# Attention scores from stacked rounded parts and rests, in a two-layer cross-attention and mixture-of-experts kernel

## The edit

The scores of two heads take one product instead of parts of three. After the projection of a group, the rounded parts and rests of the queries and of the keys are written to DRAM (`qk_d`) and read back stacked on 96 partitions: rounded, rest, rounded for the queries (`QX`) and rounded, rounded, rest for the keys (`KX`, two heads on 32 rows, block-diagonal). One product over 96 rows then sums the three terms, for 256 columns; a unit has two of them. In the second layer the mask product is split into two of 256 columns.

The order within a group becomes normed rows, queries, keys, values. The routing moves from the output projection's bank `BO_` to the projections' bank `BK`, with its steps spread over more steps `s`, and the ranks are copied to `RK`. The norms of all but the first and the last group are applied by GpSimd instead of VectorE. The step list starts at -28 instead of -21.

```diff
-FIRST, LAST = -21, 146
+FIRST, LAST = -28, 147
+X0, Q0, K0, V0 = (0, 1), (2, 4), (5, 6), (8, 10)
...
+        qk_d = [nc.dram_tensor(n, (NG, 2, 256, 1024), F32, kind="Internal").ap() for n in ("qk_scr", "qk1_scr")]
...
-                    w.wait_ge(*v_q[L, g, 1])
-                    w.wait_ge(*d_k[b % 2][L, b, 7])
+                    w.wait_ge(*d_k[r][L, b // 2, 5])
+                    w.wait_ge(*d_q[r][L, b // 2, 2])
                     if i >= 3:
                         w.wait_ge(*a_p[L, i - 3])
-                    js = slice(j * 128, j * 128 + 128)
-                    kh, kl = (KX[:, b % 2, p, m, 4 * z:4 * z + 4, :].rearrange("p h k -> p (h k)") for p in range(2))
-                    ins = three(e, bank[:, :], (QR[:, g % 2, 0, m, js], QR[:, g % 2, 1, m, js]), (kh, kl), True, L == 0)
...
+                    js = slice((b % 2) * 128, (b % 2) * 128 + 128)
+                    for c in range(2):
+                        o, pk = bank[:, c * 256:(c + 1) * 256].rearrange("p (a k) -> p a k", a=2), 2 * (i % 4) + c
+                        ins = e.matmul(o, QX[0:96, r, pk, js], KX[0:96, r, pk, :, js], start=True, stop=L == 0)
+                        if L == 1:
+                            ins = e.matmul(o, IR[:, :], MK[:, g % 2, j:j + 1, :].to_broadcast([128, 2, 128]), start=False, stop=True)
...
                         if s == p.lt[t]:
-                            w.wait_ge(*v_xr[k])
-                            if (L, "lt", p.key, t) in before7:
-                                w.wait_ge(*before7[L, "lt", p.key, t])
+                            w.wait_ge(*ln2(*k))
+                            bank_free(w, L, "lt", p.key, t)
                             for j in range(p.lo, p.hi):
-                                ins = e.transpose(BO_[:, j * 128:(j + 1) * 128], xr(p.g)[:, 0, j, t * 128:(t + 1) * 128], ident)
+                                ins = e.transpose(BK[:, j * 128:(j + 1) * 128], xr(p.g)[:, 0, j, t * 128:(t + 1) * 128], ident)
...
+                    if s == p.e0 + 3 and g < NG - 1:
+                        w.wait_ge(*p_c.now)
+                        if g:
+                            w.wait_ge(*d_sc[(g - 1) % 2][L, g - 1, 0, 1, G - 1])
+                            w.wait_ge(*m_lt[L, g - 1, 0, 1])
+                        for j in range(G):
+                            ins = e.tensor_scalar(XR[:, 0, j, 0:D], X[:, g * G + j], mv[:, 1, j, 0:1], rs[:, 1, 1, j:j + 1], ALU.subtract, ALU.mult)
...
+        def sp_stack(e, w, L, h):
+
+            g, r, ns = h // 2, h % 2, slice((h % 2) * 256, (h % 2) * 256 + 256)
+            if h >= 2:
+                w.wait_ge(*m_s[L, 8 * (h - 2) + 7])
+            w.wait_ge(*d_qd[L, g])
+            for n in range(3):
+                src = qk_d[L][g, 0].rearrange("(c a) (z n) -> a z c n", c=8, z=2)[:, (0, 1, 0)[n], :, ns]
+                e.dma_start(QX[32 * n:32 * n + 32, r].bitcast(F32), src).then_inc(*d_q[r](L, h, n))
+            w.wait_ge(*d_kd[L, g])
+            w.wait_ge(*s_kz[L, r])
+            for n in range(6):
+                q, a = n // 2, n % 2
+                src = qk_d[L][g, 1].rearrange("(c b a) (z n) -> b a z c n", c=8, b=2, z=2)[a, :, (0, 0, 1)[q], :, ns]
+                e.dma_start(KX[32 * q + 16 * a:32 * q + 16 * a + 16, r, :, a, :].bitcast(F32), src).then_inc(*d_k[r](L, h, n))
...
-                if (b := bat(s, -8)) is not None:
...
-                    for h in range(8):
-                        hs = slice(16 * h, 16 * h + 16)
-                        e.dma_start(KX[hs, v, :, :, h, :].rearrange("p z m k -> p (z m) k").bitcast(F32),
-                                    KT[hs, g % 2, j].rearrange("p z m k -> p (z m) k").bitcast(F32)).then_inc(*d_k[v](L, b, h))
+                if (g := grp(s, Q0[1] + 1)) is not None:
+                    w.wait_ge(*v_q[L, g, 1])
+                    e.dma_start(qk_d[L][g, 0].rearrange("(m p) n -> p m n", m=2), U1[:, 2048:4096].rearrange("p (m n) -> p m n", m=2)).then_inc(*d_qd(L, g))
+                if (g := grp(s, K0[1] + 1)) is not None:
+                    w.wait_ge(*v_k[L, g, 1])
+                    e.dma_start(qk_d[L][g, 1].rearrange("(m p) n -> p m n", m=2), U1[:, 0:2048].rearrange("p (m n) -> p m n", m=2)).then_inc(*d_kd(L, g))
+                for n in range(2):
+                    if (g := grp(s, (8, 12)[n])) is not None:
+                        sp_stack(e, w, L, 2 * g + n)
```

More of the change, by code:

```diff
@@ L113, in __init__ @@
         self.e0 = 16 * g + 4 * hi + 8
-        self.lt = (self.e0 + 4, self.e0 + (6 if g < NG - 1 else 5))
-        self.e1 = self.e0 + (8 if g < NG - 2 else 7 if g < NG - 1 else 6)
-        self.d = (2, 4, 5) if g < NG - 2 else (1, 3, 4) if g < NG - 1 else (1, 2, 3)
+        late = g == NG - 1
+        self.lt = (self.e0 + 4, self.e0 + 5)
+        self.e1 = self.e0 + (6 if late else 7)
+        (self.max, self.index, self.sel, self.gates, self.exp, self.gates2, self.rk, self.rank, self.rows, self.scatter) = (
+            self.e1 + k for k in ((1, 1, 1, 1, 1, 2, 2, 3, 3, 3) if late else (1, 2, 3, 3, 4, 5, 4, 5, 6, 7)))
 PARTS = [Part(g, 0, G) for g in range(NG - 1)] + [Part(NG - 1, 0, G - 1), Part(NG - 1, G - 1, G)]
 NU = 4 * B
-FIRST, LAST = -21, 146
+FIRST, LAST = -28, 147
+X0, Q0, K0, V0 = (0, 1), (2, 4), (5, 6), (8, 10)
 def grp(s, k):
@@ L210, in program @@
         WS = XRf[:, 0:8 * D].rearrange("p (w t n) -> p w t n", w=4, t=2)
-        KT = U1[:, 0:4096].bitcast(F32R).rearrange("p (r b z m k) -> p r b z m k", r=2, b=G, z=2, m=2)
+        KT, QT = (U1[:, i * 2048:(i + 1) * 2048].bitcast(F32R).rearrange("p (m z n) -> p z m n", z=2, m=2) for i in range(2))
         LT = U2[:, 0:1024].rearrange("p (t n) -> p t n", t=2)
@@ L250, in program @@
         d_mi = mark("d_mi", range(NG), 16)
-        d_k = [mark(f"d_k{r}", [(L, b, h) for L, b in bats if b % 2 == r for h in range(8)], 16) for r in range(2)]
+        d_kd, d_qd = mark("d_kd", grps, 16), mark("d_qd", grps, 16)
+        halves = [(L, h) for L in LL for h in range(B // 2)]
+        d_k = [mark(f"d_k{r}", [k + (n,) for k in halves if k[1] % 2 == r for n in range(6)], 16) for r in range(2)]
+        d_q = [mark(f"d_q{r}", [k + (n,) for k in halves if k[1] % 2 == r for n in range(3)], 16) for r in range(2)]
         d_yl = [mark(f"d_yl{r}", [b for b in range(B) if b % 2 == r], 16) for r in range(2)]
@@ L313, in w_raw, with ln1, ln2, uses_bk @@
             return U1[:, n * 1024:n * 1024 + NFs[L] * D // 2]
-        def bank7(L):
+        def ln1(L, g):
+            return p_ln1[L, g] if g else v_ln1[L, g]
+        def ln2(L, *key):
+            return (p_xr if key[0] < NG - 1 else v_xr)[(L,) + key]
+        def uses_bk(L):
             out = []
             for s in range(FIRST, LAST):
[L319 to L324, removed]
+                for name, at, empty in (("xt", X0, v_xt), ("q", Q0, v_q), ("k", K0, v_k), ("v", V0, a_v)):
+                    for n in range(2):
+                        if (g := grp(s, at[n])) is not None:
+                            out.append(((name, g, n), empty[L, g, n]))
                 for p in PARTS:
@@ L327, in bank7, with bank_free @@
                         if s == p.lt[t]:
-                            out.append((("lt", p.key, t), a_lt, (L,) + p.key + (t,)))
+                            out.append((("lt", p.key, t), a_lt[(L,) + p.key + (t,)]))
                     if s == p.e1:
-                        out.append((("lg", p.key), v_lg, (L,) + p.key))
-                    if s == p.e1 + p.d[1]:
-                        out.append((("rk", p.key), v_pi, (L,) + p.key))
+                        out.append((("lg", p.key), v_lg[(L,) + p.key]))
+                    if s == p.rk:
+                        out.append((("rk", p.key), v_rk[(L,) + p.key]))
             return out
-        before7 = {}
+        before = {}
         for L in LL:
[L337 to L340, removed]
+            uses = uses_bk(L)
+            for (_, empty), (use, _) in zip(uses, uses[1:]):
+                before[(L,) + use] = empty
+        def bank_free(w, *use):
+            if use in before:
+                w.wait_ge(*before[use])
         def banks_out(w, L):
@@ L398, in pe_attention @@
                         w.wait_ge(*s_ir[0])
-                        ins = e.matmul(bank[:, :], IR[:, :], MK[:, g % 2, j:j + 1, :].to_broadcast([128, 4, 128]), start=False, stop=True)
-                    ins.then_inc(*m_s(L, i))
[L401 to L409, removed]
+                    js = slice((b % 2) * 128, (b % 2) * 128 + 128)
[4 more added lines that the diff above has]
+                            ins = e.matmul(o, IR[:, :], MK[:, g % 2, j:j + 1, :].to_broadcast([128, 2, 128]), start=False, stop=True)
+                    ins.then_inc(*m_s(L, i))
                 for t in range(2):
-                    if (g := grp(s, 6 + t)) is not None:
-                        w.wait_ge(*v_ln1[L, g])
-                        w.wait_ge(*(v_xt[L, g, 0] if t else v_k[L, g, 1]))
+                    if (g := grp(s, X0[t])) is not None:
```

(96 more changed lines are left out.)

158 lines of the change are left out of this document (71 added, 87 removed).

## What the kernel has to compute

```python
q, k, v = proj(layernorm(x), W_Q, b_Q), proj(ctx, W_K, b_K), proj(ctx, W_V, b_V)   # 16 heads of 16
scores = einsum('bhqd,bhkd->bhqk', q, k) / sqrt(16)       # second layer: mask and causal term subtracted
attn = softmax(scores, axis=-1)
out = einsum('bhqk,bhkd->bhqd', attn, v)                  # first layer: then @ W_O + b_O
x = x + tanh(g_xattn[L]) * out
h = layernorm(x)
logits = h @ router_w                                     # top 2 of 8 experts, gates from the logits
x = x + tanh(g_ffn[L]) * sum_of_the_two_experts(h)
```

## Baseline

| what | before |
|---|---|
| median of three executions | 1922.28 us (1920.34 to 1927.74) |
| the profiled execution: its own time, its span | 1924.63 us, 1922.8 us |
| TensorE busy, weight loads busy | 1699.8 us (88%), 1607.9 us (84%) |
| VectorE, ScalarE, GpSimd busy | 1211.2, 1195.6, 792.4 us |
| chain that ended last, TensorE's share | 80% |
| the scores' three products, mean of one (128x512) in 100 to 450 us | 517, 426, 430 ns |
| DMA packets, MB moved | 209514, 265.60 |

### One profiled run, no edit

One profiled execution on the slowest core, in us unless ns is written; L12 is line 12 of the kernel. 1 busy time (PEld: TensorE's weight loads), 2 busy tenths in 40 slices (PEclk: granted clock), 3 DMA queues, 4 the chain that ended last, 5 costly groups with the idle time before them and its releaser, 6 DMA issues.

```text
span 1922.8 us, 36389 instructions
## 1 busy us (share of the span) xinstructions
PE 1699.8 (88%) x12444; PEld 1607.9 (84%) x12444; DVE 1211.2 (63%) x2859; ACT 1195.6 (62%) x2795; POOL 792.4 (41%) x877
## 2 busy tenths in 40 slices
PE   4999999998399999999967999999996499999990
PEld 2898888897399999999965989888885499999990
DVE  3555556544477777777755676656745666666665
ACT  2775556654288888888844765655553377777760
POOL 2123332223356666666651123223213356666650
PEclk9998888988599999999988998988987699999995
DMA  2112221112477777788742222322121477777757
GB/s 90 47 48 63 61 55 51 45 39 77 124 218 227 235 232 230 224 232 236 228 134 62 62 63 75 83 67 78 44 51 56 143 231 236 232 228 231 234 183 270
DMA packets 209514, 265.60 MB, mean 138 GB/s; under 512 B 28224, under 2 KB 155460, under 8 KB 209200
## 3 DMA queue, kind: packets, MB, share of 16 engines
q1 hardware_dynamic: 189840, 222.36, 39.8%
q0 software_dynamic: 13632, 35.13, 5.0%
q10 hardware_dynamic: 5856, 5.77, 0.9%
HBM read 202.89 MB, written 45.69 MB: 129 GB/s over the span
## 4 chain that ended last, share of the span: by engine, by line
PE 80%; DVE 8%; DMA 3%; issue 3%; ACT 3%; POOL 2%; another core or an unknown queue 1%; SPq 1%; POOLq 0%; DVEq 0%; ACTq 0%
PE ps L363 19%; PE ps L365 19%; PE ps L364 19%; PE ps L484 10%; PE ps L383 6%; PE ps L494 2%; PE ps L465 2%; PE ps L399 1%; ACT U L555 1%; POOL xs_scr L1132 1%; DMA U<-ys_scr 1%; PE ps L415 1%; PE ps L458 1%; DVE X L1331 1%
## 5 line engine op out<-in xcount | busy, mean ns | idle before, releaser
L1035 POOL TENSOR_TENSOR KXR<-U,KXR 128x1024 fp32r<-128x1024 f32 (+1 forms) x156 | 334.6, 2145 | 305.3 <-ACT KXR L645 304.4
L363 PE MATMUL ps<-QR,KXR 128*128 128x256 f32 x1248 | 355.2, 285 | 8.2 <-DVE QR L1039 8.2
L364 PE MATMUL ps<-QR,KXR 128*128 128x256 f32 x1248 | 354.6, 284 | 0.0
L365 PE MATMUL ps<-QR,KXR 128*128 128x256 f32 x1248 | 354.2, 284 | 0.0
L645 ACT ACTIVATE KXR<-U 128x1024 fp32r<-128x1024 f32 (+1 forms) x312 | 287.7, 950 | 77.5 <-PE ps L365 63.7
L484 PEld LDWEIGHTS ps<-VA,U 128*128 128x128 f32 x2048 | 284.1, 208 | 17.9 <-issue 4.6
L555 ACT ACTIVATE U<-ps,mx 128x128 f32<-128x128 f32 x1024 | 293.7, 387 | 4.4 <-DVE mx L912 4.4
L484 PE MATMUL ps<-VA,U 128*128 128x17 f32 x2048 | 272.2, 266 | 5.8 <-DVE U L901 3.1
L363 PEld LDWEIGHTS ps<-QR,KXR 128*128 128x128 f32 x1248 | 238.5, 191 | 9.5 <-DVE QR L1039 9.5
L562 ACT ACTIVATE U<-ps 128x512 f32<-128x512 f32 x256 | 158.7, 621 | 136.6 <-PE ps L383 115.6
L364 PEld LDWEIGHTS ps<-QR,KXR 128*128 128x128 f32 x1248 | 238.6, 191 | 0.0
(11 more groups left out here) (190 smaller groups left out, 3948.7 us busy)
## 6 DMA issues: line engine op xcount, KB each, us to landing
U<-in_wpack SPq DMA_DIRECT2D x234, 512.0 KB
U<-xs_scr SPq DMA_DIRECT2D x78, 257.0 KB
U<-in_wpack SPq DMA_DIRECT2D x78, 256.0 KB
KXR<-U SPq DMA_DIRECT2D x512, 32.0 KB
U<-in_ctx_t SPq DMA_DIRECT2D x16, 512.0 KB, 3.9
U<-ys_scr SPq DMA_DIRECT2D x32, 256.0 KB, 3.0
U<-ys_scr SPq DMA_DIRECT2D x16, 512.0 KB, 10.2
XR<-in_L_ffn_b SPq DMA_DIRECT2D x39, 128.0 KB
```

Source lines behind the costliest of these rows:

```text
L363: e.matmul(o, wh, xh, start=first, stop=False)
L364: e.matmul(o, wh, xl, start=False, stop=False)
L365: return e.matmul(o, wl, xh, start=False, stop=done)
L1035: e.tensor_tensor(w_cols(L, WL, n), w_raw(L, n), hi, ALU.subtract).then_inc(*l_w[n](L, i))
```

## Measured

The kernel now needs 9.3% more time.

| what | before | after |
|---|---|---|
| median of ten runs each | 1928.45 us | 2108.18 us |
| ratio, 95% interval | | 1.0926, 1.0893 to 1.0959 |
| the profiled execution: its own time, its span | 1924.63, 1922.8 us | 2097.62, 2095.8 us |
| mean granted clock over the span | 0.909 | 0.828 |
| TensorE busy | 1699.8 us | 1711.1 us |

A forecast was written before the change was run, and what follows sets the result against it. TensorE was taken to set the pace in attention. From 1922 us, 138 for shorter scores and 10 for stalls went, 25 for starts and 10 for waits came: 1809 us; a partly better clock made it 1800 us, range 1725 to 1865.

The forecast's parts named there:

- the shorter score products: Attention scores: three 512-column products become two of 256, saving 0.47 us a unit over 256 units, about 138 us at clock 0.87.
- short stalls: Moving the routing out of the output projection's bank takes a few short stalls away, some 10 us.
- longer starts of the two layers: Ahead of each layer's first unit, one DRAM write and read in turn cost 12 us, about 25 us for both layers.
- new waits: Inside the attention stages, the first half's keys arrive barely four units after they are written; 10 us allowed.
- the round trip of queries and keys: Through DRAM, 2 MB written and 3 MB read per group; on the path only ahead of each layer's first unit.
- late stacks: Stacked loads late for every group, TensorE idle and its clock dropping; 12 us in 16 groups, about 2000 us; any slowdown 0.07.
- a falling clock: Case where only TensorE's clock falls, to about 0.75: the saving is eaten and the time stays near 1930 us.
- the norms fit on GpSimd: In the attention stage with routing, GpSimd is busy 105 of 336 us, so the moved norms fit there.
- a microsecond of TensorE work taken away is mostly a microsecond of the end: In attention, TensorE sets the pace until ScalarE or the loop from scores through exponential and transpose takes over.

## Review

### Why the prediction was wrong

The forecast was 1800 us (1725 to 1865): of 1922 us, 138 were to go with the shorter score products and 10 with short stalls, and 25 were to come for longer starts of the two layers and 10 for new waits. The kernel went from 1928 to 2108 us.

**The main cause of the measured loss** is two new waits of TensorE in the groups of four batches, for stacked keys that come back late from DRAM (85.4 us in all) and for normed rows ahead of the routing that GpSimd delivers late (65.6 us), and the half clock that follows a wait (0.50 from 258 to 270 us, behind waits of 3.2 and 8.8 us). With the later groups' DRAM traffic left out and that norm back on VectorE together, the changed kernel took 1948 us instead of 2108 (one run), 160 us of the 180 lost, though 27.6 us of waits for the rows were left. Alone the first brought 90 us (one run), the second 35: taking one wait away leaves the other or makes it longer. With all the traffic kept and only the wait for keys taken away, the wait for rows grew from 65.6 to 107.4 us, and 30 us were won. **The gain that was to outweigh this was mostly not there**: the shorter pass alone, in the kernel before, won 39 us and not 138, because the clock fell with it and TensorE stood still somewhat longer. Added up with the longer starts (31 us), these come to some 2080 us; what makes up the other 28 us was not told apart.

**That the round trip of queries and keys lies on the path only ahead of each layer's first unit, with 10 us of waits inside the stages,** is the first step that failed: inside the stages TensorE waited 61.8 us for keys. The forecast sized a load by one that landed in 3.9 us beside little other traffic. Now the keys' write (1 MB), 3 MB of loads, the next context, the next x and the routing's scatters meet in one stretch; the DMA engines are full for 24 us, and the loads land after 9.5 to 10.5 us, the unchanged context load after 8.8 instead of 3.9. The first half's keys are written five steps ahead of their use, 16 us at the old 3.2 us a step (413 us from the first to the last value product, over 128 units), while the write (5.3 us), the issue of six loads (2.95 us) and the last load's landing (10.5 us), as measured in the changed kernel, follow each other: 18.8 us. The prediction named late stacks as the way to the other side, at about 2000 us, and thought it unlikely; it named a falling clock too, but as another case, and here both came together.

**That the norms fit on GpSimd because it was busy only 105 of 336 us** failed too, because a busy share doesn't tell when an engine gets to its work. The norm of a group took 4.86 us instead of 4 x 0.41 us, stood in GpSimd's order behind scatters that the change issues later, and had to wait for them to land (in one group it began 7.07 us after GpSimd's last work, and 1.06 us after it with the traffic left out). The Trainium skill, in GPSIMD Engine Reference (its opening), puts VectorE at roughly twice GpSimd's speed for elementwise work; here it is three times (0.41 against 1.22 us for one 128x256 operation), and the measurement decides.

**That a microsecond of TensorE work taken away is mostly a microsecond of the end, 138 us at the granted 0.87,** is the step that failed in its mechanism. The size of the work was right (0.47 us a unit forecast, 0.45 measured at full clock); the term took the clock as given, and the clock fell when the work went. The shorter pass alone, in the kernel before, won 39 us (1885.5 against 1924.6 us): the granted clock of the last 96 and 100 us of the two stages was 0.69 and 0.65 instead of 0.86 and 0.91, that of the first stage's bulk 0.85 instead of 0.92. TensorE also stood still for 59 instead of 35 us there, so a part of the missing gain is waiting. In the changed kernel with the traffic left out and the norm on VectorE, the clock was 0.60 and 0.62 at the stages' ends while TensorE was busy 92 of 94 and of 95 us; in the first layer it had fallen behind a wait of 1.95 us and did not come back in 72 us without a gap, so waiting is not what kept it down. Adding two unneeded 512-column products over 128 rows to every unit of that kernel raised the clock to 0.99 and 0.97 in the bulk and 0.85 and 0.77 at the end, and the time was 1917 us, not the 2070 to 2095 us that a constant clock asks for; the waits that the added work filled account for some 38 us of that. The same two products in the last 24 units of each layer of the changed kernel raised the clock there from 0.65 to 0.87 and 0.89, over 96 rows it was 0.68 and 0.65, with TensorE standing still equally long in both runs. So in this kernel the clock was higher with wide products over all 128 rows among the narrow ones (transposes, 17-column value products) and their weight loads than without, and most of what was saved in columns was paid back in clock. What it is about these products that counts, their rows or their values, is open.

The Trainium skill, in TensorE: Matmul & The Clock Gate (Part 1), says that "the default state is throttled, and activity releases the throttle", and under HAM oscillation (how this bites in real kernels) that a wait for DMA can throttle it in every round. The second the trace bears out: behind the two waits between 252 and 265 us the clock was 0.50. The first it doesn't bear out for busy time: in the changed kernel with the traffic left out and the norm on VectorE, TensorE was busy 72.00 of 72.00 us from 392 to 464 us, and the clock stayed at 0.50.

**The 25 us for the longer starts** were right in size: the first value product starts at 68.7 instead of 59.1 us in the first layer, and in the second 552 instead of 530 us after the first experts begin, 31 us in all. **The 10 us of short stalls** that were to go with the routing's move to the projections' bank were not tested by themselves. The shared bank is not what cost the time, though: with it, but with the traffic left out, the norm on VectorE and the wide products added, the two stages took 787 us from the first value product to the last, where the kernel before took 834.

### What to carry to other kernels

Before work is taken off a busy TensorE, look at its granted clock: here it fell when wide products over 128 rows were taken away, and that slowed everything else on the engine. Measure the gain with that one edit alone. Size a new DMA path by what else is in flight where it lands, and compare write plus load with the time between write and use. Work moved to an engine with a low busy share can still come late: look at what stands before it in that engine's order and at whose landing it waits for.

### What the runs showed of the hardware

- TensorE, busy without a gap on narrow products and weight loads, stayed at half clock (0.50, 1.2 GHz) for 72 us. The stretch is from the changed kernel with the traffic left out and the norm on VectorE (PE busy, clock, DMA share, GB/s):

```profile
392.00:464.00 72.00, 72.00 (x349) 0.50 0.05 16
```

- At the end of the changed kernel's two attention stages, two added 512-column products a unit over 128 rows shortened the last 24 units from 87.9 to 76.2 us in the first layer and from 86.5 to 75.6 us in the second; over the 96 stacked rows they lengthened them to 95.3 and 99.9 us. The granted clock there was 0.87 and 0.89 over 128 rows, 0.68 and 0.65 over 96.
- With the DMA engines full for 24 us in a group, an unchanged 512 KB load landed after 8.8 us instead of 3.9 us.
- A layer norm's last step on a 128x256 tile took 1.22 us on GpSimd and 0.41 us on VectorE.
